# A fused two-layer attention and expert kernel: order of eviction and gathers in the second attention, and where batch 1's keys and values are projected

## The edit

On VectorE the eviction of group 2 (`evacuate(b - 1, 2)`) goes ahead of the high half of the same step. On GpSimd gathers are issued six steps ahead where they were five, and in the prologue gathers 4, 5 and 6 stand further forward. The keys and values of batch 1 are projected before `turn(-2)`, ahead of the first queries; 18 dummy matmuls (`warm(TURN_WARM)`) that stood there are gone. ScalarE takes the projections in the new order (it walks the same `step_fills`), and VectorE makes the low halves of batch 1's values right behind batch 0's normal.

```diff
@@ -123,9 +123,9 @@
 def step_fills(b):
 
     if b < 0:
-        order = [(name, 0) for name in (("k0", "k1", "v0", "v1") if b == -2 else ("q0", "q1"))]
+        order = [(name, n) for n in range(2) for name in ("k0", "k1", "v0", "v1")] if b == -2 else [("q0", 0), ("q1", 0)]
     elif b == 0:
-        order = [("q0", 1), ("k0", 1), ("q1", 1), ("k1", 1), ("v0", 1), ("v1", 1), ("q0", 2), ("k0", 2)]
+        order = [("q0", 1), ("q1", 1), ("q0", 2), ("k0", 2)]
     else:
         order = [("q1", b + 1), ("k1", b + 1), ("oT0", b - 1), ("oT1", b - 1), ("q0", b + 2), ("k0", b + 2), ("y", b - 1),
                  ("v0", b + 1), ("v1", b + 1)]
@@ -152,7 +152,7 @@
 XMOVE = {n: b for b in STEPS1 for n in moved_at(b)}
 
 
-NWARM, GAP_WARM, TAIL_WARM, TURN_WARM = 12, 3, (10, 10, 2, 50), 18
+NWARM, GAP_WARM, TAIL_WARM = 12, 3, (10, 10, 2, 50)
 
 NT0, PER = E0 * CAP // (2 * P), CAP // (2 * P)
 NT1, TILES1 = NB + E1, NB + E1 - 1
@@ -648,22 +648,23 @@
                     root_before(1)
                     fetch(3)
                     bias(0)
+                    fetch(4)
                     root_before(2)
-                    fetch(4)
                     bias(1)
+                    fetch(5)
                     low_halves(0, 0)
                     bias(2)
                     root_before(3)
+                    fetch(6)
                     low_halves(0, 1)
                     bias(3)
-                    fetch(5)
                     for b in range(1, STEPS1[-1] + 1):
                         if inside(b + 3):
                             root_before(b + 3)
                         if inside(b - 2):
                             root_after(b - 2)
-                        if inside(b + 5):
-                            fetch(b + 5)
+                        if inside(b + 6):
+                            fetch(b + 6)
                         if inside(b):
                             low_halves(b, 0)
                         if inside(b + 3):
@@ -972,7 +973,6 @@
 
                     for name, n in step_fills(-2):
                         fill(name, n)
-                    warm(TURN_WARM)
                     turn(-2)
                     for name, n in step_fills(-1):
                         fill(name, n)
@@ -981,16 +981,14 @@
                     turn(-1)
 
                     score_half(0, 0)
-                    for name, n in step_fills(0)[0:4]:
-                        fill(name, n)
+                    fill("q0", 1)
+                    fill("q1", 1)
                     coarse_half(1, 0)
                     score_half(0, 1)
                     coarse_half(1, 1)
                     weigh(0, 0)
-                    fill("v0", 1)
                     turn(0)
                     weigh(0, 1)
-                    fill("v1", 1)
                     fill("q0", 2)
                     fill("k0", 2)
 
@@ -1281,12 +1279,10 @@
                             take(name, n)
                         turn(b)
                     exponential(0, 0)
-                    for name, n in step_fills(0)[0:4]:
-                        take(name, n)
+                    take("q0", 1)
+                    take("q1", 1)
                     exponential(0, 1)
-                    take("v0", 1)
                     turn(0)
-                    take("v1", 1)
                     take("q0", 2)
                     take("k0", 2)
                     for b in range(1, STEPS1[-1] + 1):
@@ -1628,6 +1624,8 @@
                     stats_before(0)
                     aggregate_before(0)
                     normal_before(0)
+                    low_values(1, 0)
+                    low_values(1, 1)
                     combine(1)
                     stats_before(1)
                     aggregate_before(1)
@@ -1652,18 +1650,16 @@
                     stats_before(4)
                     evacuate(0, 1)
                     aggregate_before(4)
-                    low_values(1, 0)
-                    low_values(1, 1)
 
                     for b in range(1, STEPS1[-1] + 1):
                         if inside(b + 4):
                             combine(b + 4)
                         if inside(b + 1):
                             half_max(b + 1, 0)
+                        if inside(b - 1):
+                            evacuate(b - 1, 2)
                         if inside(b):
                             high_half(b, 0)
-                        if inside(b - 1):
-                            evacuate(b - 1, 2)
                         if inside(b + 4):
                             stats_before(b + 4)
                         if inside(b + 3):
```

## The program it belongs to

```python
x = x + _L0_ffn_ref(_layernorm(x), ...)      # the gathers of the kernel: two expert rows for each token
# second attention, 16 heads of 64, 128 queries and 128 keys in each batch, width 128, context width 96
q = (x @ w_q).reshape(B, SQ, 16, 64)         # x is the layer norm of the line above
k = (cond @ w_k).reshape(B, SKV, 16, 64)
v = (cond @ w_v).reshape(B, SKV, 16, 64)
attn = softmax(einsum('bqhd,bkhd->bhqk', q, k) * 64 ** -0.5)
out = einsum('bhqk,bkhd->bqhd', attn, v).reshape(B, SQ, 1024) @ w_out + b_out
```

## The kernel as it stood

| what | before |
|---|---|
| time, median of 3 runs (lowest to highest) | 981.86 us (975.07 to 983.67) |
| the profiled execution: its own time, its span | 979.86 us, 978.1 us |
| busy: PE, DVE, ACT, POOL | 890.7, 587.3, 553.2, 484.7 us |
| chain that ended last: PE, DVE, issue | 63%, 18%, 9% of the span |
| all weighing evictions: `o1s` (L1520) and `rden` (L1518), 128 each | 54.4 and 23.1 us busy |
| `rden`'s engine idle before it, for PE's weighing (L938) | 48.1 us |
| gathers `gb` (L611), 64 | 62.3 us busy on POOL |
| low halves `pl` (L622), 128 | 146.4 us busy on POOL, 1163 ns each |

### One profiled run, no edit

One profiled execution on the slowest core, in us unless ns is written; L12 is line 12 of the kernel. 1 busy time (PEld: TensorE's weight loads), 2 busy tenths in 40 slices (PEclk: granted clock), 3 DMA queues, 4 the chain that ended last, 5 costly groups with the idle time before them and its releaser, 6 DMA issues.

```text
span 978.1 us, 27357 instructions
## 1 busy us (share of the span) xinstructions
PE 890.7 (91%) x10481; PEld 710.9 (73%) x10481; DVE 587.3 (60%) x1564; ACT 553.2 (57%) x1132; POOL 484.7 (50%) x591
## 2 busy tenths in 40 slices
PE   7999998787999869999999999999999987979995
PEld 3555565545998668888888888888888876975663
DVE  4678888740222656678677687776777654433432
ACT  3777777513665545665665665665665632434552
POOL 6446887572000655455455555555453330663553
PEclk8999999888999889999999999999999995998997
DMA  7730000013443135530000000000000000224440
GB/s 204 226 141 26 32 32 30 24 47 94 133 133 95 30 122 171 180 118 16 11 15 17 11 15 16 12 15 16 11 15 5 4 2 1 84 91 113 108 107 18
DMA packets 61697, 62.17 MB, mean 64 GB/s; under 512 B 8674, under 2 KB 53545, under 8 KB 60803
## 3 DMA queue, kind: packets, MB, share of 16 engines
q1 hardware_dynamic: 53634, 45.47, 15.6%
q0 software_dynamic: 7136, 14.71, 4.6%
q10 hardware_dynamic: 800, 0.24, 0.1%
HBM read 32.99 MB, written 28.39 MB: 63 GB/s over the span
## 4 chain that ended last, share of the span: by engine, by line
PE 63%; DVE 18%; issue 9%; POOL 3%; ACT 3%; DMA 2%; SPq 0%; DVEq 0%; POOLq 0%
PE sf L889 6%; PE sf L881 6%; PE jf L873 6%; PE of L938 5%; PE sf L1125 4%; PE sf L902 4%; PE sf L1083 4%; DVE cmxb L1535 4%; PE sf L1093 4%; DVE cmx L1388 3%; PE sf L740 2%; PE sf L877 2%; PE of L779 2%; DVE ph L1529 2%; PE of L1139 2%
## 5 line engine op out<-in xcount | busy, mean ns | idle before, releaser
L622 POOL TENSOR_TENSOR pl<-pT,ph 128x512 bf16<-128x512 f32 x128 | 146.4, 1163 | 112.3 <-DVE ph L1529 108.9
L611 POOL DMA_INDIRECT gb<-eo,slots x64 | 62.3, 974 | 105.3 <-DMA eo<-rows 89.9
L1256 ACT ACTIVATE pT<-sf 128x1024 f32<-128x1024 f32 x64 | 65.6, 1025 | 73.9 <-PE sf L908 73.9
L1388 DVE TENSOR_REDUCE cmx<-mf 128x8 bf16<-128x1024 f32 x64 | 78.3, 1224 | 30.0 <-PE mf L766 29.4
L1535 DVE TENSOR_REDUCE cmxb<-mf 128x8 bf16<-128x1024 f32 x64 | 78.2, 1221 | 23.0 <-PE mf L925 23.0
L902 PEld LDWEIGHTS sf<-qTs,kTs 64*128 64x128 f32 x1024 | 64.6, 194 | 24.8 <-issue 23.0
L573 POOL DMA_INDIRECT buf<-gu,slots x64 | 63.9, 998 | 28.3 <-issue 13.7
L902 PE MATMUL sf<-qTs,kTs 64*128 64x128 f32 x1024 | 77.1, 292 | 0.0
L889 PE MATMUL sf<-ctxT,wk 96*128 96x128 f32 x512 | 72.8, 286 | 2.9 <-issue 1.7
L636 POOL TENSOR_TENSOR rstd<-veF,mhalf 128x1 f32<-128x1 f32 x32 | 17.6, 550 | 112.0 <-DVE veF L1583 112.0
L1193 ACT ACTIVATE pTf<-sf 128x1024 f32<-128x1024 f32 x64 | 62.6, 1020 | 12.8 <-PE sf L748 12.8
(11 more groups left out here) (263 smaller groups left out, 2606.0 us busy)
## 6 DMA issues: line engine op xcount, KB each, us to landing
buf<-zero SPq DMA_DIRECT2D x12, 516.0 KB, 8.6
rows<-buf SPq DMA_DIRECT2D x47, 129.0 KB, 2.2
buf<-zero SPq DMA_DIRECT2D x20, 256.0 KB, 3.9
rows<-buf SPq DMA_DIRECT2D x40, 128.0 KB, 2.2
eo<-rows SPq DMA_DIRECT2D x40, 128.0 KB, 2.1
gu<-in_gu SPq DMA_DIRECT2D x4, 1024.0 KB, 5.9
rows<-in_x SPq DMA_DIRECT2D x8, 256.0 KB, 5.3
gu<-in_w SPq DMA_DIRECT2D x2, 1024.0 KB, 5.9
```

What stands on the lines that cost most here:

```text
L611: nc.gpsimd.indirect_dma_start(out=gb[t % 4 * 2 + k][:, :], out_offset=None, in_=eo0[:, :], in_offset=bass.IndirectOffsetOnAxis(ap=slots0[ ...
L622: nc.gpsimd.tensor_tensor(pl[h][:, :, c, :], pT[h][:, :, c, :], ph[h][:, :, c, :], ALU.subtract)\
L1256: nc.scalar.activation(pT[h][:, :, :, :].rearrange("p r c n -> p r (c n)"), S1, ACT.Exp, scale=D1 ** -0.5)\
L1388: nc.vector.reduce_max(to, mf[:, :, :].rearrange("p c (j k) -> p c j k", j=QH), AX.X)\
```

## Measured

Faster: a run takes 3.0% less time than it did.

The kernel after takes 951.35 us (945.74 to 954.17), the kernel before 980.38 us (975.07 to 983.67, 4 runs of each): 29 us less, a ratio of 0.970 with a 95% interval of 0.964 to 0.977. The two profiled executions are 34.2 us apart in span (978.1 and 943.9 us), since that of after was the fastest of its runs (945.74 us).

The account below looks back on a forecast made before the run. The prediction took TensorE to bound the second attention. About 15 us from the steps and 8 us net at the turn made 23 us, from 982 to 958 us, range 947 to 970.

Parts of the forecast that it names:

- The steps: Second attention: with the eviction first, nearly all of TensorE's 15.3 us wait ahead of weighing group 3 goes; about 15 us.
- The later high half costs nothing: High half on VectorE, 0.6 us later, feeds GpSimd, whose result is needed two to three us afterwards; no cost.
- The turn: Start of the second attention: earlier gathers and projections, less GpSimd's time for gathers, gain about 8 us net.
- The gathers: At the turn, gathers 5 and 6 issued ahead of the low halves should be there in time; 7 us.
- The projections of batch 1's keys and values: At the turn, TensorE's 1.17 us bank wait goes, and four projections fill a wait in which dummy matmuls ran.
- the clock behind the wait: Within the way to no gain: a TensorE clock that falls in the stall, helping to eat the 23 us.
- The way to the other side: At the turn, expert loads and zero writes released early onto gathers 2 to 4 could eat 23 us, ending at 985.

Follow-up runs that it names:

- The swap in step 31: The kernel before with the eviction of group 2 ahead of the high half in step 31 alone, the last step with scores; 973.71 us, ratio 0.996.
- a kernel with the swap: The kernel before with the eviction of group 2 ahead of the high half in every step, and nothing else; 960.52 us, ratio 0.984.

## Afterwards

### Why the prediction was right, and where it was short

The forecast was 958 us (its own terms, 982 less 23, give 959); the kernel took 951.35.

**The steps: right, term by term.** The forecast was that TensorE's wait for the weighing's bank, 0.53 us a step and 15.3 us in all, goes nearly whole. With the eviction order changed and nothing else, the 29 steps from batch 0's output to batch 29's took 406.96 us where they took 422.10, and the kernel 960.5 us, by the ratio 15.9 us less (12.4 to 19.4) than before. That is the main cause of the measured 29 us. The step fell from 14.63 to 14.06 us. The sum came out right by two things that nearly cancel, and that is luck: of the 15.3 us in 29 waits, 4.8 us in 4 belong to the drain, where 3.7 us in 4 remain, so the steady waits are 10.4 us in 25, or 0.42 us each; but the weighing, which took 0.64 us behind a wait, takes 0.50 right behind other work, and 0.42 + 0.14 is the 0.56 us that a step lost. With VectorE's order untouched and TensorE's second scores put into the wait, the wait went as well and the step fell, to 14.37 us; 0.20 us went into longer pieces on TensorE and 0.10 into a new short wait.

**The later high half costs nothing: right.** GpSimd's low halves start later, and the layer norm of a batch ahead (`xn`), which VectorE makes beside them, now takes 1.20 us where it took 0.65, yet TensorE was busy for all of a window of 144.6 us.

**The turn: right in kind, too small in size.** This is the term that was off: "net at the turn: about 8 us". In the profiles the turn lost 12.1 us, from 53.8 to 41.7, in one execution each. Three kernels with the turn of before, two of them with one order changed in its first step, took 49.7, 52.6 and 57.4 us there, so about 8 us of scatter stand beside this. The gathers were credited with 7 us; moved alone they gave 6.2 (2.5 to 9.8). The projections of batch 1's keys and values were credited with the 1.17 us wait for a bank that they removed; moved alone they gave 9.2 us (5.7 to 12.5). Three things come together in them: the wait for the bank; four projections, 3.7 us of TensorE, that leave the path for a stretch in which it ran dummy matmuls; and the expert loads, which start 20 us earlier and are over when gather 5 is issued, so that its landing takes 3.85 us of the chain instead of 7.97. Those three were read from the traces and not taken apart further.

What the forecast counted as a risk of the change, and not as a gain, is the clock behind the wait. In the profile of before it fell to 0.57 once VectorE had stood for the gather, and the pieces from the weighing to the second transposes took 5.62 us; in that of after they took 3.20 at full clock, 2.4 us less. With the gathers moved alone the clock fell as well, to 0.51 behind a wait of 2.47 us for the bank; with the projections moved alone it fell to 0.76 in a window of 5 us behind the rest of the gather's wait. With both moved it stayed at 1.00 there. So each of the two takes away a stall that the other leaves, and the turn is 41.7 us together where it is 47.0 and 46.6 alone; that reading rests on the waits in the traces, since the 5 us by themselves lie within the scatter.

**The way to the other side: real, but small.** It was that the expert loads, released early, fall onto gathers 2 to 4, and that the stall eats the gain. They did fall onto gathers. But with the whole change VectorE waited for one gather only, 1.40 us for the second one of batch 2: that one was issued at 325.32 and its addition came to its turn at 331.2, six us later, so a landing of over 7 us cost 1.4 and no more. The clock did fall at the turn, to 0.52 in one window of 5 us, about as in the kernel before (0.51), which fell a second time.

**The drain: not foreseen.** 5.0 us in the last two outputs and 2.5 us behind them. The swap in step 31 is 1.1 us of this; most of the rest goes with TensorE's clock, which held in the profiled execution after and fell in that before, and fell too in a kernel with the swap. Part of what the profiled executions differ beyond the medians' 29 us is this.

The sum of the three parts measured alone, 15.9 + 6.2 + 9.2 = 31.3 us, lies within the interval of the whole (22.9 to 35.6). By the medians the parts sum to 36.1 us against 29, so whether they overlap is not settled.

### What to carry to other kernels

Where a saturated engine waits once a step for a buffer, look at what stands ahead of the emptying on the other engine: an operation whose result is needed later may go behind it, at no cost. The wait can be filled from either side, but new neighbours on TensorE have a price of their own, so compare the durations of the pieces and not the waits alone. Before work is pulled forward, follow what its completion releases: here projections released 1 MB loads, and that decided where gathers landed.

### What the runs showed of the hardware

- A gather lands in a median of 2.6 us. Before, the one issued 0.3 us behind the first expert load was waited for until 7.6 us after its issue, and its twin, issued 1.3 us later, landed in 8.0 us.
- TensorE's pieces cost more in another order. With the weighing, which uses all 128 rows, between two groups of matmuls that use 64, the weighing took 0.59 us for 0.50, and the coarse scores behind it 0.33 for 0.22. The Trainium skill, in TensorEngine Tiling (Array Packing), section Key Properties, says that changing the tiling mode drains the engine; the trace agrees, at about 0.1 us for each of the two pieces.
- The granted clock is not the kernel's alone. At the last two outputs it was 1.00 or fell to 0.50, that is from 2.4 to 1.2 GHz, in kernels with the same code there, after stretches in which TensorE waited for evictions; the last output projection took 3.77 us before and 2.04 after. The Trainium skill, in TensorE: Matmul & The Clock Gate, section What's actually happening, says that the moment at which the clock rises varies from run to run; the traces, one for each kernel, fit that but do not show it.
- VectorE's addition of gathered rows takes 350 ns as a rule and took 2.57 us at the turn after, beside the low halves on GpSimd (2.27 us for two). The Trainium skill, in SBUF — State Buffer, section Who interferes with whom, says that a VectorE operation with two inputs in SBUF and a GpSimd operation that reads SBUF exclude each other; the trace agrees in that the addition ended 0.15 us behind the low halves, though its record starts 0.15 us ahead of theirs, while GpSimd was still issuing a gather (until 343.09).
